# A decoder layer on one core: a scan moved ahead of a bias, a residual copy moved to ScalarE, and routing weights of three steps issued earlier

## The diff under test

VectorE no longer copies half A's residual into `acc`; ScalarE does, between its SiLU of step 1's first half and half B's first normalisation. On VectorE the scan of unit 30 now stands ahead of `norm_shift(1, 2)`, the bias that this normalisation waits for. On SyncE the routing weights of steps 3, 4 and 5 are issued ahead of the gate and up weights of steps 5, 6 and 7, not behind them. All other instructions and data are the same.

```diff
@@ SyncE
             for step in range(4, STEPS):
+                if 4 < step < HALF_STEPS + 2:
+                    load_weights(step - 2)
                 for n in loads_of(step):
                     load_gate_up(n)
-                if step > 4:
+                if step >= HALF_STEPS + 2:
                     load_weights(step - 2)
                 for n in loads_of(step):
                     load_down(n)
@@ ScalarE
             hi_gate_up(2)
             silu_gate(1, 0, NC)
+            act.wait_ge(acc_open, 2)
+            act.activation(acc[:, 0:TOK], x_res[:, 0:4, :].rearrange("p t d -> p (t d)"), ACT.Copy).then_inc(acc_set, 1)
             norm1_silu(1)
             norm1_x1(1)
             silu_gate(1, 1, NC)
@@ VectorE
-            def set_acc(half):
-                dve.wait_ge(acc_open, half + 2)
-                dve.tensor_copy(acc[:, half * TOK:(half + 1) * TOK],
-                                x_res[:, 4 * half:4 * half + 4, :].rearrange("p t d -> p (t d)")).then_inc(acc_set, 1)
+            def set_acc_b():
+                dve.wait_ge(acc_open, 3)
+                dve.tensor_copy(acc[:, TOK:], x_res[:, 4:, :].rearrange("p t d -> p (t d)")).then_inc(acc_set, 1)
@@ VectorE
             for c in range(NC):
                 weigh_first(c)
-            set_acc(0)
+            scan(0, 2 * STATES - 2)
             norm_shift(1, 2)
-            scan(0, 2 * STATES - 2)
             hidden(1, 0)
             times_c_of(2 * STATES - 2)
@@ VectorE
-                    set_acc(1)
+                    set_acc_b()
```

## The program it belongs to

```python
# x: (4, 256, 256) float32; ctx: (4, 256, 128)
x = layernorm(x + attention(x))          # 16 heads of 128, causal
x = layernorm(x + mamba(ctx, gate=x))    # below
x = layernorm(x + moe(x) + shared(x))    # 16 experts of 176, top 4, and a shared one of 704

def mamba(hidden, z):                    # d_inner 256, 16 states
    u  = silu(conv(in_proj(hidden)))
    dt = softplus(...)
    for t: state = state * exp(dt[t] * A) + (dt[t] * u[t]) * B[t]; y[t] = sum(state * C[t])
    return (y + D * u) * silu(z)

def moe(x):
    for each expert e:
        h = silu(x @ gate_w[e].T) * (x @ up_w[e].T)
        acc += w_dense[:, e] * (h @ down_w[e].T)
```

## The kernel as it stood

| What | us |
|---|---|
| median of 3 runs | 616.92 (615.92 to 619.54) |
| profiled execution, device time | 616.37 |
| profiled execution, span | 614.4 |
| TensorE (PE) busy | 570.6, 93% of the span |
| VectorE (DVE) busy | 440.8, 72% |
| ScalarE (ACT) busy | 379.4, 62% |
| GpSimd (POOL) busy | 431.8, 70% |

### Profiler output for the unedited kernel

The page is one execution under the profiler, slowest core; times in us unless marked ns, Lnnn a source line. Parts: engine busy times, 40 slices in busy tenths (PEclk is TensorE's granted clock), DMA queues, the critical chain, the costliest instruction groups (busy, mean ns, idle before and its releaser), DMA issues.

```text
span 614.4 us, 10479 instructions
## 1 busy us (share of the span) xinstructions
PE 570.6 (93%) x3580; PEld 498.4 (81%) x3580; DVE 440.8 (72%) x831; ACT 379.4 (62%) x884; POOL 431.8 (70%) x364
## 2 busy tenths in 40 slices
PE   7799899999999999989989898789999999999995
PEld 4748788988989889889888776678888888888884
DVE  3748989999989799898989978755454533544445
ACT  4779789968778687777896936165453332323223
POOL 3915967685788859974564897568887787676763
PEclk9879999999999999999999997999999999999998
DMA  6043165654756766666383564245553344343421
GB/s 245 1 113 103 47 168 124 147 126 115 178 126 147 173 140 156 147 135 154 79 222 81 139 158 134 87 148 165 160 162 99 112 124 122 109 107 100 116 66 68
DMA packets 40265, 78.40 MB, mean 128 GB/s; under 512 B 4532, under 2 KB 13116, under 8 KB 40092
## 3 DMA queue, kind: packets, MB, share of 16 engines
q1 hardware_dynamic: 34864, 60.11, 34.5%
q0 software_dynamic: 4736, 16.78, 14.1%
q10 hardware_dynamic: 620, 0.94, 0.7%
HBM read 58.94 MB, written 2.10 MB: 99 GB/s over the span
## 4 chain that ended last, share of the span: by engine, by line
PE 49%; DVE 20%; ACT 15%; issue 7%; POOL 5%; DMA 3%; SPq 0%; ACTq 0%; POOLq 0%; DVEq 0%
PE ring L1530 12%; PE ring L1531 11%; PE ring L1532 11%; DVE state L1183 6%; PE acc L1532 4%; PE acc L1531 4%; PE acc L1530 4%; DVE stage L1191 3%; ACT prob L806 3%; DVE pT_lo L1127 2%; ACT prob L815 2%; ACT prob L804 2%; DVE z_lo L1127 2%; ACT prob L813 2%; POOL dbu L488 1%
## 5 line engine op out<-in xcount | busy, mean ns | idle before, releaser
L1409 DVE TENSOR_TENSOR over_v_hi<-over_pT_hi,ring 128x512 f32<-128x512 f32 x54 | 37.0, 684 | 85.7 <-PE ring L1532 76.4
L521 POOL TENSOR_TENSOR dbu<-dtu,bc 128x1024 f32<-128x1024 f32 x32 | 82.5, 2579 | 19.7 <-DVE state L1183 18.6
L1530 PE MATMUL ring<-xT_hi,wqk_hi 128*128 128x512 f32 x208 | 85.1, 409 | 5.6 <-DVE over_v_hi L1409 2.7
L1531 PE MATMUL ring<-xT_lo,wqk_hi 128*128 128x512 f32 x208 | 83.0, 399 | 0.0
L1532 PE MATMUL ring<-xT_hi,wqk_lo 128*128 128x512 f32 x208 | 82.7, 398 | 0.0
L1009 ACT ACTIVATE over_pT_hi<-ring 128x512 f32<-128x512 f32 x56 | 33.4, 598 | 79.2 <-PE ring L1532 75.8
L1183 DVE TENSOR_TENSOR_SCAN state<-da,dbu 128x1024 f32<-128x1024 f32 x31 | 77.3, 2494 | 0.8 <-ACT da L821 0.8
L1429 DVE TENSOR_TENSOR over_v_hi<-over_v_hi,over_v_lo 128x512 f32<-128x512 f32 x54 | 59.9, 1112 | 21.4 <-DMA over_v_lo<-w_blocks 16.0
L1530 PE MATMUL ring<-xT_hi,over_u 128*128 128x512 f32 x140 | 55.7, 398 | 4.2 <-DVE v_lo L1127 1.7
L1191 DVE TENSOR_TENSOR stage<-state,bc 128x1024 f32<-128x1024 f32 x32 | 58.0, 1814 | 0.1
L681 POOL TENSOR_TENSOR q_lo<-over_v_hi,q_hi 128x512 fp32r<-128x512 f32 x28 | 37.5, 1350 | 28.9 <-ACT q_hi L1016 27.6
(11 more groups left out here) (232 smaller groups left out, 1988.3 us busy)
## 6 DMA issues: line engine op xcount, KB each, us to landing
bc<-bc_dram SPq DMA_DIRECT2D x64, 256.0 KB, 4.5
y<-stage POOLq DMA_DIRECT2D x31, 512.0 KB, 6.9
over_v_lo<-w_blocks SPq DMA_DIRECT2D x16, 512.0 KB
over_v_lo<-w_blocks SPq DMA_DIRECT2D x22, 256.0 KB
wqk_raw<-in_wqk SPq DMA_DIRECT2D x18, 256.0 KB, 4.3
wv_raw<-in_wf SPq DMA_DIRECT2D x14, 256.0 KB, 3.0
wqk_raw<-in_wf SPq DMA_DIRECT2D x14, 256.0 KB, 2.6
dt<-in_wf SPq DMA_DIRECT2D x12, 256.0 KB, 2.9
```

The costliest lines, as they stand in the source:

```text
L521: pool.tensor_tensor(dbu[:, s % 2, :].rearrange("p (m t) -> p m t", t=CH), dtu[:, :, half * CH:(half + 1) * CH], b_all[:, s, :].unsqueeze( ...
L1409: dve.tensor_tensor(hid[:, s], silu_g[:, s], bank(3 + 2 * c), ALU.mult).then_inc(hid_d, 1)
L1530: pe.matmul(dst, lhs[0], rhs[0], start=start and n == 0, stop=False, skip_group_check=True)
L1531: pe.matmul(dst, lhs[0], rhs[1], start=False, stop=False, skip_group_check=True)
```

## On the chip

The changed kernel takes 612.21 us (median of 21 runs, 608.53 to 616.82) where the kernel before, run beside it, takes 615.92 us (21 runs, 614.03 to 621.42). The profiled execution took 608.53 us.

A forecast was written before the change was run, and what follows sets the result against it. TensorE was taken as fully busy from about 420 us, waiting in short spells between 361 and 420, where savings move the end. 616.9 - 3.3 - 2.5 - 0.3 gave about 610.8; predicted 611.0 us, range 607.5 to 615.0.

The forecast's parts named there:

- the two places of the gain: Two short spells of TensorE waiting between 361 and 420 us: behind the last head, and around the weighing at 395.00.
- The weights' term: Second spell, weighing at 395.00: routing weights issued some 4 us sooner save about 2.5 us, step 4's perhaps 0.3 more.
- The order's term: First spell, behind the last head: scan covers the waits for residual bank and bias; step 1's product comes 3.3 us sooner.
- its way to the other side: ScalarE's copy ends late, scan delays bias, normalisations and gate; TensorE's clock drops: 618 us; slower by over 0.5% had 0.03.
- ScalarE's copy: First spell: the residual copy, moved to ScalarE, fits its idle time ahead of the bias; no size of its own.
- The clock: Behind TensorE's 2.7 us wait for step 1's product: granted clock of 0.60 probably goes with the wait; not counted.

## Review

### Why the prediction was right, and where a step was off

**The whole.** Forecast was a saving of about 6 us to 611.0 us, with a range of 607.5 to 615.0; measured are 612.21 us and a saving of 3.9 us (ratio 0.9936, 0.9914 to 0.9957). The direction, the range and the two places of the gain held. The size was about a half too large, and the time came out closer than the saving also because the kernel before measured 615.92 us this time and not 616.9. Within the sum two errors partly cancelled: the term of VectorE's order was too large and that of the weights too small. That part of the agreement is luck.

**The main cause** of the measured gain is the earlier fetch of the routing weights. With the SyncE part alone the kernel took 613.27 us against 616.68, by the ratio 3.9 us less (1.9 to 5.8), as much as the whole change; with VectorE's and ScalarE's part alone it took 614.71, 2.8 us less (0.8 to 4.8). These intervals overlap; the traces tell the two apart. Up to the end of step 0's weighing, VectorE's product of the hidden part with the routing weights, VectorE has the same instructions in all kernels. What remains of the trace from there, the tail, is 250.55 us before, 246.89 with the weights alone, 248.55 with the engines' part alone and 245.85 with both; tails of these traces are good to about 0.5 us. So of the 4.7 us the weights give 3.7 when they come first and 2.7 on top of the engines' part, and the engines' part gives 2.0 or 1.0.

**The weights' term, forecast 2.8 us, was a little small.** The prediction took 2.5 us for step 3's weighing, which stood idle for its routing weights, and 0.3 us for step 4's. The weighing of step 3 stood idle 2.68 us, and the timeline only wrote "issue" for it; that its weights were missing was inferred from the order of SyncE's transfers. The run with only the weights issued earlier bears it out: SyncE issues them 3.9 us sooner, counted from step 0's weighing (20.96 us behind it in place of 24.88), that weighing comes 2.67 us sooner, and TensorE's wait for half B's normalised tokens falls from 2.9 to 0.3 us. Step 4's weighing idled 2.62 us for a transfer. I had counted 0.3 us for it, as TensorE's only wait behind it was short; but VectorE in that idle time also held back the next product, and from step 3's weighing to the router's first reduction another 1.2 us went (behind step 0's weighing, step 3's weighing and the reduction stand at 31.15 and 48.35 us before, at 28.48 and 44.46 with the weights alone, so 2.67 us at the first and 3.89 at the second).

**The order's term, forecast 3.3 us, was the step that failed.** The prediction put the scan ahead of the small bias that half B's normalisation needs, let it run for free while VectorE waited for that bias, and so had VectorE's first product of step 1 come 3.3 us sooner. The scan was not free: it ran beside GpSimd's split of the hidden part, and the first such split took 3.14 us in place of 1.28. The power that the bias needs stands behind the split on GpSimd, so the bias came 1.84 us later (5.58 us behind the weighing of step 0 in place of 3.74), VectorE idled 3.38 us, and step 1's product came 1.54 us sooner (6.76 us behind the weighing in place of 8.30) and not 3.3. In the tail the order was worth 2.0 us alone and 1.0 us on top of the weights. The prediction had named a delayed bias only as its way to the other side, at 618 us and together with a late copy on ScalarE; the bias came late, the copy did not, and the time still fell. With the bias put back ahead of the scan, and ScalarE's copy kept, the two splits took 2.53 us again, so neither the copy nor the transfers slowed them. With GpSimd's power ahead of the split the product came another 3.5 us sooner, but what was saved came back as longer splits on GpSimd, and the tail moved by 0.6 us only. That kernel's six runs have a median of 610.03 us, 7.5 us less than before (4.9 to 10.0); how much of that over the changed kernel is real stays open. The Trainium skill, "SBUF — State Buffer", section "SBUF: two separate sides", says that VectorE and GpSimd share one pair of ports as an exclusive lock, held for the whole instruction, and that a VectorE operation with two SBUF inputs takes it against a GpSimd operation that reads SBUF. The trace agrees: the scan reads two SBUF tensors and ended at 363.16 us, and the held-up split ended at about 364.25 (361.11 + 3.14), 1.09 us later, near a whole split of 1.28.

**More of the order's gain was lost on the way.** Of the 1.54 us at step 1's first product 0.77 are left at step 2's (17.76 us behind step 0's weighing before, 16.99 after) and 0.94 at step 3's (27.79 and 26.85). Between the first two the weighing of step 1 took 2.04 us in place of 1.28, with GpSimd's rounding and split of weights beside it. Behind them the weighing of step 2's second half took 1.75 us in place of 1.21, but the gating of half B (the products that make `y`) took 3.45 us in place of 4.57, so nothing more was lost. The changed kernel's tail is 1.0 us shorter than that with the weights alone (246.89 - 245.85), and this is what the order adds once the weights are early; the times themselves (0.9936 and 0.9937) do not separate the two kernels.

**The clock.** The prediction took the wait and the clock of 0.60 behind it for something that "probably" goes, and rightly gave it no time in the sum. The run with the weights alone has the same wait of 2.66 us and a clock of 1.00 behind it, and its next products come at the same distances as in the kernel before. The run with the bias back ahead of the scan has a wait of 2.59 us and a clock of 0.57 in four of the microseconds behind it, and its tail is as long as that with the weights alone (246.68 and 246.89). TensorE had slack there: it begins the down products of step 1, for which it needs GpSimd's next split, 17.55 us behind the weighing before and 17.53 with the weights alone.

**ScalarE's copy.** The forecast that it fits ScalarE's idle time held: it took 1.02 us inside an idle time of 4.8 us (3.76 were left before the bias arrived). By itself it brought nothing: with the weights early, the copy on ScalarE and the bias ahead of the scan as before, the tail was 246.68 us against 246.89 with the weights alone.

### What to carry to other kernels

A long VectorE operation that reads two SBUF tensors was not free here in an idle time of VectorE, as GpSimd worked on SBUF just then on what VectorE waited for: look for such a pair, and add the lengths of both before you count on an overlap. Look instead for transfers that a consumer idles for and that stand behind others in a queue's program order; moving their issue ahead cost nothing here and gave most of the gain. For changes of half a per cent, compare traces from the last common instruction in front of the change, take the scatter of a tail from a stretch that the change leaves alone, and look at a wait's successors before counting it.

### What the runs showed of the hardware that was not expected

- The hold goes both ways. The same scan takes 2.28 us where it starts 0.23 us ahead of GpSimd's split, and 3.46 where a GpSimd split of 1.28 us starts beside it; then the GpSimd operation behind that split is written with 2.37 us in place of 0.41. The recorded starts of that second pair are 0.02 us apart, with the scan's the earlier (368.77 and 368.79 before the change), so they do not tell which of the two gets its way. The trace shows the hold as length of the held instruction, not as a wait.
- A low clock did not follow each such wait of TensorE: after a wait of 2.7 us for the same product the granted clock of the stretch was 0.60 in the kernel before and 1.00 with the weights alone, and after one of 2.59 us it was 0.57 with the bias back ahead of the scan. Neither clock moved the products behind it.
- Ahead of the change, with the same instructions, step 0's weighing ended between 360.95 and 367.25 us in the six profiled executions. From 20 to 80 us the granted clock was 0.97 in the earliest and 0.89 in the two latest, with 0.91 to 0.94 in the three between them. This scatter is larger than the change, and is probably a good part of why single runs of one kernel differ by several microseconds.
